# Later ranks, half the sets of rank products, an earlier z and a copy moved to ScalarE in a graph and expert kernel

### What is the reference?

```python
z = _layernorm(x)                        # first norm
h = layer_norm(z, ln_gamma, ln_beta)     # norm of the norm
conv = adj @ h @ W_rel + b_rel + h @ W_root
x1 = x + z + relu(conv)
f = _layernorm(x1)                       # second norm
_, idx = top_k(f @ Wg + bg, 2)           # two experts of eight for each token
mask = one_hot(idx).sum(-2)
y = sum over the two: gelu(f @ W1[e] + b1[e]) @ W2[e] + b2[e]
out = x1 + f + y
```

### What was edited?

TensorE does `ranks` at the end of its even unit, behind `products`, and VectorE reads the ranks in the next, odd unit, in the middle of `stats1`. `counts` is gone but for two places: even pairs rank the graphs forwards and odd pairs backwards, so that the totals of the last pair stay in the bank in the right form, and the seven `ones` products of one pair serve also to complete the one before it, with the sum of both `onehot` tiles (`hot_sum`, a new operation of VectorE). ScalarE does `normed(n)` in its unit n, ahead of `adj_transposed(n)`, and not at the start of unit n + 1; it takes the copy of the second means over from VectorE, put ahead of the square root in `stds2`. VectorE does `coefs` ahead of `stats2`.

```diff
+def last_graph(pair):
+    return 0 if pair % 2 else 2 * UB - 1
...
             def stds2(n):
                 act.wait_ge(s_bn2, n + 1)
+                act.activation(row[:, n % ROWS_DEEP, :, E + MEAN], st2[:, n % 2, :, 1], ACT.Copy)
                 act.activation(std2[:, n % 2], st2[:, n % 2, :, 2], ACT.Sqrt, bias=eps1[:, 0:1], scale=1.0 / P)\
                     .then_inc(s_std2, 1)
...
             for n in range(UNITS + 1):
-                if n >= 1:
-                    normed(n - 1)
                 if n < UNITS:
                     stds1(n)
...
                 if n < UNITS:
+                    normed(n)
                     adj_transposed(n)
...
-            def means2(n):
-                dve.wait_ge(s_bn2, n + 1)
-                dve.tensor_copy(row[:, n % ROWS_DEEP, :, E + MEAN], st2[:, n % 2, :, 1])
...
+            def sum_of_marks(pair):
+                if pair > 0:
+                    dve.wait_ge(s_hot, pair + 1)
+                    dve.tensor_tensor(hot_sum[:, :, :], onehot[:, 0], onehot[:, 1], ALU.add).then_inc(s_sum, 1)
...
+                ranked = (n - 7) // 2 if n % 2 and n >= 7 else None
...
                     for b in range(0, UB, 2):
                         stats1(n, b)
                         some(1)
+                        if ranked is not None:
+                            if b == 0:
+                                ranks_of_own(ranked)
+                            else:
+                                positions(ranked)
...
                     rstds1(n)
                 some(1)
+                if n < UNITS:
+                    coefs(n)
                 for b in range(0, UB, 2):
                     if 3 <= n:
                         stats2(n - 3, b)
                     some(1)
-                if n < UNITS:
-                    coefs(n)
+                if placing:
+                    sum_of_marks(pair)
...
-                if 3 <= n:
-                    means2(n - 3)
                 some(1)
-                if placing:
-                    ranks_of_own(pair)
-                    next(early, None)
-                    positions(pair)
...
             def ranks(pair):
+                if pair > 0:
+                    pe.wait_ge(s_rread, pair)
...
+                    pe.matmul(ps_r[:, rest], tri_rest[:, :], onehot[:, (pair - 1) % 2, rest], start=False, stop=False,
+                              skip_group_check=True)
                 pe.wait_ge(s_hot, pair + 1)
-                last = pe.matmul(ps_r, tri[:, :], onehot[:, :, :], start=False, stop=False, skip_group_check=True)
+                pe.matmul(ps_r, tri[:, :], onehot[:, pair % 2], start=False, stop=False, skip_group_check=True)
+                if pair > 0:
+                    pe.wait_ge(s_sum, pair)
                 for b in range(PB - 1):
-                    m = PB - 1 - b
-                    last = pe.matmul(ps_r[:, b + 1:PB], ones[:, :], onehot[:, b:b + 1].to_broadcast([P, m, NG]),
+                    here, later = (b, slice(b + 1, PB)) if pair % 2 == 0 else (PB - 1 - b, slice(0, PB - 1 - b))
+                    hot = onehot[:, 0, here:here + 1] if pair == 0 else hot_sum[:, here:here + 1]
+                    last = pe.matmul(ps_r[:, later], ones[:, :], hot.to_broadcast([P, PB - 1 - b, NG]),
                                      start=False, stop=False, skip_group_check=True)
                 last.then_inc(s_rank, 1)
...
-                if n % 2 == 0 and n >= 6:
-                    ranks((n - 6) // 2)
-                if n % 2 == 1 and n >= 7:
-                    counts((n - 7) // 2)
                 if n < UNITS:
                     adj_transposes(n)
                 products(n - 1)
+                if n % 2 == 0 and n >= 6:
+                    ranks((n - 6) // 2)
+                if n == 2 * EARLY_PAIRS + 5:
+                    counts(EARLY_PAIRS - 1)
```

More of the change, by code:

```diff
@@ L217, in build @@
         code = sb("code", [P, PB])
-        onehot = sb("onehot", [P, PB, NG], BF16)
+        onehot = sb("onehot", [P, 2, PB, NG], BF16)
+        hot_sum = sb("hot_sum", [P, PB, NG], BF16)
         rank_m = sb("rank_m", [P, PB, NG])
@@ L339, in build @@
         s_hot = sem("onehot_ready")
+        s_sum = sem("onehot_sum_ready")
         s_rank = sem("ranks_in_psum")
@@ L824, in early_table @@
             def early_table():
-                dve.wait_ge(s_cnt, EARLY_PAIRS)
-                dve.tensor_tensor(cnt_e[:, :], ps_r[:, 0], wide_base, ALU.subtract).then_inc(s_te, 1)
+                dve.wait_ge(s_cnt, 1)
+                dve.tensor_tensor(cnt_e[:, :], ps_r[:, last_graph(EARLY_PAIRS - 1)], wide_base, ALU.subtract).then_inc(s_te, 1)
                 yield
@@ L879, in mark @@
                 if pair > 0:
-                    dve.wait_ge(s_cnt, pair)
-                dve.tensor_tensor(onehot[:, :, :], tab[:, None, T_CODE:T_CODE + NG].to_broadcast([P, PB, NG]),
+                    dve.wait_ge(s_rank, pair)
+                dve.tensor_tensor(onehot[:, pair % 2], tab[:, None, T_CODE:T_CODE + NG].to_broadcast([P, PB, NG]),
                                   code[:, :, None].to_broadcast([P, PB, NG]), ALU.is_equal).then_inc(s_hot, 1)
+            def sum_of_marks(pair):
+                if pair > 0:
+                    dve.wait_ge(s_hot, pair + 1)
+                    dve.tensor_tensor(hot_sum[:, :, :], onehot[:, 0], onehot[:, 1], ALU.add).then_inc(s_sum, 1)
             def ranks_of_own(pair):
                 dve.wait_ge(s_rank, pair + 1)
-                dve.tensor_tensor(rank_m[:, :, :], ps_r, onehot[:, :, :], ALU.mult).then_inc(s_rread, 1)
+                dve.tensor_tensor(rank_m[:, :, :], ps_r, onehot[:, pair % 2], ALU.mult).then_inc(s_rread, 1)
             def positions(pair):
@@ L908, in settled @@
                     dve.wait_ge(s_tb, steps)
-                dve.wait_ge(s_cnt, PAIR_UNITS)
-                step(dve.tensor_tensor(cnt[:, :], ps_r[:, 0], late_base[:, :], ALU.subtract))
+                dve.wait_ge(s_cnt, 2)
+                step(dve.tensor_tensor(cnt[:, :], ps_r[:, last_graph(PAIR_UNITS - 1)], late_base[:, :], ALU.subtract))
                 yield
@@ L1131, in last_pairs @@
                 mark(PAIR_UNITS - 2)
+                sum_of_marks(PAIR_UNITS - 2)
                 yield
@@ L1141, in last_pairs @@
                 mark(PAIR_UNITS - 1)
+                sum_of_marks(PAIR_UNITS - 1)
                 yield
@@ L1156, in _ @@
             low_part(0)
+            ranks_of_own(PAIR_UNITS - 3)
+            positions(PAIR_UNITS - 3)
             rstds2(UNITS - 3)
@@ L1175, in _ @@
             steps(4)
-            means2(UNITS - 2)
-            means2(UNITS - 1)
             dve.wait_ge(s_b2, 3)
@@ L1258, in ranks @@
             def ranks(pair):
+                if pair > 0:
+                    pe.wait_ge(s_rread, pair)
+                    if pair == EARLY_PAIRS:
+                        pe.wait_ge(s_te, 1)
+                    done = last_graph(pair - 1) if pair == EARLY_PAIRS else None
+                    rest = slice(0 if done != 0 else 1, PB if done != PB - 1 else PB - 1)
+                    pe.matmul(ps_r[:, rest], tri_rest[:, :], onehot[:, (pair - 1) % 2, rest], start=False, stop=False,
+                              skip_group_check=True)
                 pe.wait_ge(s_hot, pair + 1)
-                if pair == EARLY_PAIRS:
-                    pe.wait_ge(s_te, 1)
-                last = pe.matmul(ps_r, tri[:, :], onehot[:, :, :], start=False, stop=False, skip_group_check=True)
+                pe.matmul(ps_r, tri[:, :], onehot[:, pair % 2], start=False, stop=False, skip_group_check=True)
+                if pair > 0:
+                    pe.wait_ge(s_sum, pair)
                 for b in range(PB - 1):
-                    m = PB - 1 - b
-                    last = pe.matmul(ps_r[:, b + 1:PB], ones[:, :], onehot[:, b:b + 1].to_broadcast([P, m, NG]),
+                    here, later = (b, slice(b + 1, PB)) if pair % 2 == 0 else (PB - 1 - b, slice(0, PB - 1 - b))
+                    hot = onehot[:, 0, here:here + 1] if pair == 0 else hot_sum[:, here:here + 1]
+                    last = pe.matmul(ps_r[:, later], ones[:, :], hot.to_broadcast([P, PB - 1 - b, NG]),
                                      start=False, stop=False, skip_group_check=True)
@@ L1272, in counts @@
                 pe.wait_ge(s_rread, pair + 1)
[L1273 to L1277, removed]
+                b = last_graph(pair)
+                pe.matmul(ps_r[:, b:b + 1], tri_rest[:, :], onehot[:, pair % 2, b:b + 1], start=False, stop=False,
+                          skip_group_check=True).then_inc(s_cnt, 1)
             def chunk_transpose(c):
@@ L1360, in _ @@
             up(0)
-            counts(PAIR_UNITS - 3)
             back(UNITS - 1)
@@ L1376, in _ @@
                     ranks(PAIR_UNITS - 2)
-                if c == 4:
-                    counts(PAIR_UNITS - 2)
                 if c == 6:
```

### Where does the old version spend its time?

One profiled execution on the slowest core, in us unless ns is written; L12 is line 12 of the kernel. 1 busy time (PEld: TensorE's weight loads), 2 busy tenths in 40 slices (PEclk: granted clock), 3 DMA queues, 4 the chain that ended last, 5 costly groups with the idle time before them and its releaser, 6 DMA issues.

```text
span 466.8 us, 13075 instructions
## 1 busy us (share of the span) xinstructions
PE 442.4 (95%) x3750; PEld 419.3 (90%) x3750; DVE 334.8 (72%) x1389; ACT 358.2 (77%) x977; POOL 296.7 (64%) x303
## 2 busy tenths in 40 slices
PE   3989999999999989999999999999999999999992
PEld 3778888888888878999999999999999999999992
DVE  3799999999999988879665565565565565565551
ACT  3678877787888786967768788788788788788771
POOL 0753777777777676367777777565565565665663
PEclk9999999999999999999999999999999999999998
DMA  8954666676555363366556556565556565565530
GB/s 236 297 118 136 215 190 206 215 218 190 150 172 151 95 220 108 116 196 215 184 193 214 202 186 220 192 200 189 189 198 201 184 201 196 176 197 190 176 133 2
DMA packets 89366, 84.84 MB, mean 182 GB/s; under 512 B 13176, under 2 KB 73218, under 8 KB 89296
## 3 DMA queue, kind: packets, MB, share of 16 engines
q1 hardware_dynamic: 79200, 66.80, 46.0%
q0 software_dynamic: 9088, 17.07, 10.4%
q10 hardware_dynamic: 1008, 0.14, 0.2%
HBM read 30.53 MB, written 22.66 MB: 114 GB/s over the span
## 4 chain that ended last, share of the span: by engine, by line
PE 67%; DVE 27%; issue 3%; ACT 1%; DMA 1%; POOL 0%; POOLq 0%; DVEq 0%; ACTq 0%
PE bank L1325 29%; PE bank L1311 19%; DVE row L737 6%; PE bank L1306 5%; PE bank L1288 4%; DVE pr L707 4%; PE bank L1230 4%; DVE st L714 3%; DVE st L745 2%; PE bank L1211 2%; DVE kappa L729 1%; PE bank L1266 1%; DVE onehot L881 1%; DVE row L752 1%; PE bank L1255 1%
## 5 line engine op out<-in xcount | busy, mean ns | idle before, releaser
L520 POOL DMA_INDIRECT out_rows<-x_adj,out_ids x156 | 155.6, 997 | 87.5 <-DVE x_adj L1058 45.4
L616 ACT ACTIVATE gT<-bank,wbuf 128x256 f32<-128x256 f32 (+1 forms) x368 | 132.3, 442 | 53.0 <-PE bank L1311 33.7
L511 POOL DMA_INDIRECT rows_by_group<-row,pos x128 | 125.7, 982 | 62.7 <-issue 39.5
L1325 PE MATMUL bank<-wbuf,gT 128*128 128x128 f32 x1248 | 154.5, 275 | 0.7 <-ACT gT L616 0.6
L1325 PEld LDWEIGHTS bank<-wbuf,gT 128*128 128x128 f32 x1248 | 146.8, 192 | 1.3 <-ACT gT L616 0.9
L1311 PE MATMUL bank<-xsT,w1buf 128*128 128x256 f32 x768 | 106.1, 287 | 0.4 <-issue 0.4
L1311 PEld LDWEIGHTS bank<-xsT,w1buf 128*128 128x128 f32 x768 | 94.6, 188 | 0.7 <-issue 0.6
L1049 DVE TENSOR_TENSOR xsT<-bank,xsT 128x256 fp32r<-128x256 f32 x64 | 27.1, 423 | 84.3 <-ACT xsT L606 84.3
L550 ACT ACTIVATE gz<-x_adj,bias,rstd 128x128 f32<-128x128 f32 x128 | 52.4, 481 | 0.0
L1015 DVE TENSOR_SCALAR xs<-rows 128x128 f32<-128x128 f32 x156 | 49.3, 359 | 0.8 <-issue 0.8
L1030 DVE SCALAR_TENSOR_TENSOR xb<-rows,b_pair 128x128 f32<-128x128 f32 x156 | 48.8, 347 | 0.0
(11 more groups left out here) (145 smaller groups left out, 598.2 us busy)
## 6 DMA issues: line engine op xcount, KB each, us to landing
w1buf<-w_hl SPq DMA_DIRECT2D x64, 256.0 KB
rows<-rows_by_group SPq DMA_DIRECT2D x64, 132.0 KB
wbuf<-experts SPq DMA_DIRECT2D x64, 129.0 KB
x_adj<-in_x SPq DMA_DIRECT2D x32, 256.0 KB, 3.4
x_adj<-in_adj SPq DMA_DIRECT2D x32, 256.0 KB, 3.8
wbuf<-experts SPq DMA_DIRECT2D x28, 257.0 KB
rows_by_group<-pad_rows SPq DMA_DIRECT2D x14, 264.0 KB
out_rows<-x_adj,out_ids POOLq DMA_INDIRECT x156, 2.4
```

Source lines behind the costliest of these rows:

```text
L511: pool.indirect_dma_start(rows_dram, bass.IndirectOffsetOnAxis(ap=pos[:, pair % 4, g:g + 1], axis=0), row[:, r, b, E:E + ROW], None).then_ ...
L520: pool.indirect_dma_start(out, bass.IndirectOffsetOnAxis(ap=out_ids[:, c % IDBUFS, j:j + 1], axis=0), ob[:, m, j], None, bounds_check=TOKE ...
L616: last = act.activation(gT[:, t, s, h, 0:size], ps_h[t][s][:, h, 0:size], ACT.Gelu, bias=wbuf[:, m, s, PACK - HT + h:PACK - HT + h + 1])
L1325: last = pe.matmul(ps_y[t][:, j], gT[:, t, s, h, j * P:(j + 1) * P], wbuf[:, m, s, HID + h * P:HID + (h + 1) * P], start=s + h == 0, stop= ...
```

### How long did it take before?

| what | value |
|---|---|
| median of 3 runs | 467.51 us (467.04 to 467.95) |
| the profiled execution | 468.97 us |
| its span | 466.8 us |
| granted TensorE clock, mean | 0.996 |
| busy over the span | TensorE 95%, ScalarE 77%, VectorE 72%, GpSimd 64% |
| 100 to 120 us, of 20.00 us | TensorE 19.33, VectorE 18.94, ScalarE 15.89, GpSimd 15.12 |
| starts of the transposes of z (L1219), three units | 100.36, 105.84, 110.78 us |

### What was predicted before the run?

A new first-stage loop between ScalarE and VectorE was to set 11.7 us a pair instead of 10.42: 1.3 x 13 = 17 us more, less 1 to 2 us at both ends, giving 483 us, 8 in 10 between 474 and 490.

### Did it help?

New time over old: 1.0321, so slower.

The changed kernel takes 482.58 us (median of 5 runs, 481.74 to 482.92) against 467.41 us for the kernel before (466.85 to 467.95): ratio 1.0321, interval 1.0306 to 1.0335. It is slower by 15.2 us. The profiled execution took 482.01 us with a span of 479.8 us; that of before, at 468.97 us, lay 1.6 us above its median, so the spans differ by 13.0 us only. The granted TensorE clock is 0.996 in both.

The account below looks back on a forecast made before the run.

Parts of the forecast that it names:

- The loop's length: First stage, ScalarE and VectorE: turns of 6.3 us in odd and 5.45 us in even units, 11.7 a pair, not 10.42.
- VectorE stands still: First stage, each turn: VectorE has only some 1.9 us of other work to fill ScalarE's 2.55 us.
- The sum: First stage: 13 pairs at 1.3 us more give 17 us, less 1 to 2 us at both ends: 483 us.
- the saving at the ends: 1 to 2 us saved at both ends, taken off the 17 us that 13 pairs add.
- What was to be gained: First stage: TensorE loses its 4.4 us wait for marks and about a third of a microsecond of products per pair.
- the floor of 10.2 us: First stage: GpSimd's scatters, 8 x about 1.28 us a pair, set the pair if the loop never closes.
- the case that the loop would not close: First stage: z and roots overlap better than read; kernel takes 464 us; chance of faster by over 0.2%: 0.12.

### Why was the prediction right?

The cause of the loss is the new place of z in ScalarE's unit. ScalarE made z of unit n ahead of the adjacency copy and of the square root of the second norm; VectorE needs that root's result near the start of its next unit, and z itself needs `coefs` of VectorE's present unit. Both engines do their work in a fixed order, so that closed a loop through both with a length of one unit: reciprocal, statistics, x1 and `coefs` on VectorE (in odd units the ranks and positions too), then z, adjacency copy, means copy and root on ScalarE. With z alone put back at the start of ScalarE's next unit, and all else as changed, the kernel took 463.8 us instead of 482.58 us; with the new place of z (and `coefs` moved up with it) alone added to the kernel before, it took 475.86 us instead of 467.18 us.

- **The loop's length.** The prediction added it up as ScalarE's 2.55 us plus VectorE's 3.75 us in odd and 2.9 us in even units, 11.7 us a pair. The changed kernel's timeline has 2.48 us for ScalarE, 3.61 and 2.97 us for VectorE, 11.54 us a pair against 10.42 before. The largest error is the ranks and positions inside the loop, taken at up to 0.78 us by their durations; taken out of it they gave back 0.57 us. Operations of VectorE overlap at their ends in the timeline: the chain that ended last has 0.30 and 0.29 us for these two.
- **VectorE stands still.** It was predicted that VectorE's other work, some 1.9 us, could not fill ScalarE's 2.55 us. The wait for the root is 17.3 us in 25 waits from 20 to 170 us, 0.69 us each. In the pair read from the timeline VectorE waited 0.86 and 0.53 us of ScalarE's 2.48, so it filled 1.62 and 1.95 us. The busy times of 60 to 150 us (TensorE, its weight loads, VectorE, ScalarE, GpSimd), before and changed:

```profile
60.00:150.00 90.00, 87.01 (x731) 77.12 (x730) 85.24 (x397) 71.99 (x208) 68.19 (x69) 1.00 0.63 188
```

```profile
60.00:150.00 90.00, 79.55 (x597) 66.67 (x598) 78.56 (x354) 65.23 (x205) 60.22 (x63) 1.00 0.55 173
```

By these shares VectorE is busy 10.07 us and idle 1.47 us of each pair, against 9.87 and 0.55 before: of the 1.12 us lost, about 0.92 is idle time.

- **The sum.** 13 pairs at 1.3 us less 1 to 2 us at both ends were to give 483 us; measured 482.58. With the measured 1.12 us, 13 pairs give 14.6 us; in the profiled executions the second stage starts 13.6 us later. Little of the saving at the ends remains: VectorE's first reciprocal of the second root comes 3.4 us earlier (24.84 us, 28.23 before), but the sixth only 0.2 us (52.62, 52.86 before), and the second stage is 0.6 us shorter. The extra length of the pair as summed and the savings were both too large and cancel, so that the time was met within 0.5 us is in part luck.
- **What was to be gained.** TensorE does save products and loses its old wait for the marks (4.4 us in 12 waits). Neither shows while the loop sets the pace: TensorE waits 11.9 us for the transposed z and 5.1 us for the sum of marks in place of it. Only with z put back does a pair fall, to 10.20 us. That is the floor of 10.2 us which the prediction put down to GpSimd's scatters, in the case that the loop would not close. The changed kernel's loop did close; with z put back it opened, and 463.8 us was measured where the prediction had 464 us for an open loop. This too is in part luck: by the profiles, only 2 us of the gain come with the shorter pairs, and 3.3 us are there at the sixth reciprocal (49.54 us, 52.86 before). What sets the 10.20 us was not separated: GpSimd's scatters follow one another without a wait and VectorE is busy 88.77 of 90 us, but the chain that ended last goes over VectorE, ScalarE and TensorE, with no scatter on it from 100 to 110 us.
- **Ranks, means and amount of work.** With ranks and positions behind `stats2` in the same unit, the same instructions took 475.25 us; with the means copy back on VectorE, 479.96 us. What lies inside the loop lengthens every turn, and what lies beside it cost nothing as long as it fitted into VectorE's wait: the copy, 0.1 us a unit, cost 2.6 us on ScalarE, which was busy 65.23 of 90 us, and not on VectorE, which was busy 78.56.

The Trainium skill, Perfetto Trace Analysis, "Optimization Strategy", says to look at the gaps of the engine to be optimized and to find which semaphore it waits on. This case's traces agree: VectorE's busy total (334.8 and 333.8 us) says nothing of a loss of 15 us, and one row of waits, VectorE's reciprocal for ScalarE's root (L759 for L550, 17.3 us), points to it.

### What carries over to other kernels?

When an operation is moved within the fixed order of an engine's work, follow each result that this engine owes to the others and ask whether the moved operation waits, in the same unit, for the engine that takes that result early in its next unit. If so, add both parts up: a loop of one unit is a floor for the unit, whatever the busy shares are. Where such a loop sets the pace, as here, an operation is priced by whether it lies inside the loop, not by how full its engine is; and a move meant to give a result sooner is worth nothing where nobody waited for that result (before, no wait of TensorE for z stands in the list of 20 to 160 us).

### What was not expected of the hardware?

An operation of VectorE on 128x4 elements took 4.16 us, where its median over the kernel is 0.154 us, beside a GpSimd operation of 4.18 us. Timeline of the kernel before, VectorE and GpSimd, from 16 us:

```profile
16.83 0.16 DVE L727 SCALAR_TENSOR_TENSOR bias<-st,rstd 128x4 f32<-128x4 f32 x1
16.87 4.18 POOL L493 TENSOR_TENSOR w_hl<-experts,w_hl 128x2048 fp32r<-128x2048 f32 x1
16.91 4.16 DVE L729 SCALAR_TENSOR_TENSOR kappa<-rstd,std 128x4 f32<-128x4 f32 x1
```

The two end within 0.02 us of each other. The Trainium skill, SBUF — State Buffer, "SBUF: two separate sides", states that VectorE operations with two SBUF inputs and GpSimd operations that read SBUF hold one port pair by turns, each for the whole instruction. These rows agree. In the changed kernel the same `kappa` took 0.15 us, as it ran ahead of that GpSimd operation. With the means copy back on VectorE, the operation hit was the bias, in an execution that took 481.62 us, the longest of four (the others 479.55 to 480.28):

```profile
17.38 4.09 DVE L733 SCALAR_TENSOR_TENSOR bias<-st,rstd 128x4 f32<-128x4 f32 x1
```

No run here isolated this. This delay is no cause of the loss, since it falls on the kernel before and not on the changed one. It may have a part in the 3.4 us by which the changed kernel's first reciprocal comes earlier, and in the 3.3 us that the kernel with z put back holds at the sixth; that is not shown.
